# A graph layer's edge counting stage rebuilt: one-hots on two engines, no DRAM round trip at the start, weights split in four pieces

### What does this kernel compute?

```python
# edge_index = stack([src, dst]); _layernorm has eps 1e-5
def _L0_gnn_ref(x, edge_index, W, b):
    n = x.shape[0]
    loops = jnp.arange(n)
    src = concatenate([edge_index[0], loops]); dst = concatenate([edge_index[1], loops])
    deg = segment_sum(ones, dst, n)
    norm = rsqrt(deg)[src] * rsqrt(deg)[dst]
    h = x @ W
    return relu(segment_sum(h[src] * norm[:, None], dst, n) + b)
x = x + _L0_gnn_ref(_layernorm(x), edge_index, L0_gnn_W, L0_gnn_b)
x = x + _L0_ffn_ref(_layernorm(x)[None], ...)[0]     # gates of one step, hidden state zero
x = x + _L1_gnn_ref(_layernorm(x), src, dst, ...)    # two layers h @ W_self + mean @ W_neigh + b
x = x + _L1_ffn_ref(_layernorm(x)[None], ...)[0]     # eight experts, weighted by a thresholded softmax
```

### What was edited?

The window starts no longer go through DRAM: VectorE spreads the groups' minima and spans on diagonals, one matmul with ones adds them into a PSUM bank for all partitions, and the following operations read it there. Source blocks come from a multiplication and rounding, not from nine comparisons. x and the graph convolution's weights are loaded earlier. GpSimd makes `hot_p` of three groups in eight (one comparison for each chunk), ScalarE that of the other five, VectorE none. The normalized rows are written by ScalarE, which with VectorE also splits the graph convolution's weights, in eight pieces; GpSimd splits all other weights in four pieces each. The products run one tile behind the counting, not two. In-degrees come from four additions on the counts, the first with uint16 results, and not from one reduction.

```diff
+ROUND = 12582912.0
+PIECES = 4
...
+BY_POOL = (2, 5, 7)
+def on_pool(n):
+    return n % 8 in BY_POOL
+def by_pool(n):
+    return n // 8 * len(BY_POOL) + sum(b < n % 8 for b in BY_POOL)
 def by_scalar(n):
-    return n - n // 8
+    return n - by_pool(n)
 def build(nc, x, src_c, dst_c, dst_g, gcn_w, gcn_b, lstm_w, lstm_b, sage_wn, sage_ws, sage_b,
...
-            sp.dma_start(gdst[:], dst_g).then_inc(edges_in, 16)
+            sp.dma_start(gdst[:], dst_g).then_inc(groups_in, 16)
             move(src_i[:], src_c, edges_in)
             move(dst_i[:], dst_c, edges_in)
-            sp.wait_ge(stat_ready, 1)
-            with nc.allow_non_contiguous_dma(reason="160 numbers"):
-                for i, t in enumerate((gmin, gspan)):
-                    sp.dma_start(stat_d[i].rearrange("(a g) -> g a", a=2), t[:]).then_inc(stat_out, 16)
-            sp.wait_ge(stat_out, 32)
-            sp.dma_start(base_b[:], stat_d[0].partition_broadcast(P)).then_inc(stat_in, 16)
-            sp.dma_start(base_r[:], stat_d[0:1, :]).then_inc(stat_in, 16)
-            sp.dma_start(span_r[:], stat_d[1:2, :]).then_inc(stat_in, 16)
-            for t in range(TILES):
-                if t:
-                    sp.wait_ge(y_ready, t)
+            move(xin[0][:], x_t[0], x_landed)
+            for h in range(HALVES):
+                sp.dma_start(w_raw[h][:], gcn_w[:, h * HALF:(h + 1) * HALF].rearrange("(k p) n -> p k n", p=128))\
+                    .then_inc(gcn_w_landed[h], 16)
+            for t in range(1, TILES):
+                sp.wait_ge(y_ready, t)
                 move(xin[0][:], x_t[t], x_landed)
-                if t == 0:
-                    for h in range(HALVES):
-                        sp.dma_start(w_raw[h][:], gcn_w[:, h * HALF:(h + 1) * HALF].rearrange("(k p) n -> p k n", p=128))\
-                            .then_inc(gcn_w_landed[h], 16)
...
             def split(n, i):
-                nc.gpsimd.tensor_copy(w_hi[i][:], w_raw[i][:]).then_inc(w_hi_made, 1)
-                pool.wait_ge(w_hi_made, n + 1)
-                nc.gpsimd.tensor_tensor(out=w_lo[i][:], in0=w_raw[i][:], in1=w_hi[i][:].bitcast(F32),
-                                        op=ALU.subtract).then_inc(w_ready, 1)
+                for c in range(PIECES):
+                    k = slice(c * KC // PIECES, (c + 1) * KC // PIECES)
+                    nc.gpsimd.tensor_copy(w_hi[i][:, k], w_raw[i][:, k]).then_inc(w_hi_made, 1)
+                    pool.wait_ge(w_hi_made, PIECES * (n - N_LSTM) + c + 1)
+                    low = nc.gpsimd.tensor_tensor(out=w_lo[i][:, k], in0=w_raw[i][:, k], in1=w_hi[i][:, k].bitcast(F32),
+                                                  op=ALU.subtract)
+                low.then_inc(w_ready, 1)
             def weights(n, i, source, landed):
...
+            pool.wait_ge(rounds_ready, 1)
+            for n in range(GROUPS):
+                if on_pool(n):
+                    if n >= SLOTS:
+                        pool.wait_ge(hist_done, n - SLOTS + 1)
+                    for c in range(2):
+                        last = nc.gpsimd.tensor_scalar(hot_p[:, n % SLOTS, c, 0:P], iota[:, 0:P],
+                                                       src_p[:, 2 * n + c:2 * n + c + 1], None, ALU.is_equal)
+                    last.then_inc(hot_p_pooled, 1)
             pool.wait_ge(dmax_ready, 1)
             nc.gpsimd.partition_all_reduce(dmax_all[:], dmax[:], P, bass.bass_isa.ReduceOp.max).then_inc(dmax_done, 1)
...
                     act.wait_ge(p_full, 2 * t + 2)
                     act.activation(z_raw[:, t, h * HALF:(h + 1) * HALF], p_bank(t, h)[0:P, :], ACT.Copy).then_inc(p_free, 1)
+            def gcn_highs(c):
+                h, c = divmod(c, PIECES)
+                k = slice(c * KC // PIECES, (c + 1) * KC // PIECES)
+                act.wait_ge(gcn_w_landed[h], 16)
+                act.activation(w_hi[h][:, k], w_raw[h][:, k], ACT.Copy).then_inc(gcn_hi_made, 1)
             act.wait_ge(const_done, 2)
             act.activation(std[1][:], ones[:], ACT.Sqrt)
             act.wait_ge(rounds_ready, 1)
...
                 t, q = divmod(n, PER_TILE)
-                if n % 8 < 7:
+                if not on_pool(n):
                     m = by_scalar(n)
-                    after = n + 1 if n % 8 < 6 else n + 2
-                    if after < GROUPS:
-                        distances(after, m + 1)
+                    if m + 1 < len(mine):
+                        distances(mine[m + 1], m + 1)
                     one_hots(n, m)
-                if q == 2:
+                if q == 1:
                     act.wait_ge(var_ready, t + 1)
-                    act.activation(std[0][:], mv[0][:, 1:2], ACT.Sqrt).then_inc(std_ready, 1)
-                if q == 5 and t >= 3:
-                    z_rows(t - 3)
-                if q in (11, 12):
-                    g = q - 11
+                    act.activation(std[0][:], mv[0][:, 1:2], ACT.Sqrt, bias=eps[:]).then_inc(std_ready, 1)
+                if q == 3:
+                    act.wait_ge(shift_ready, t + 1)
+                    act.activation(yn[0][:], xin[0][:], ACT.Identity, scale=rstd[0][:], bias=shift[:]).then_inc(y_ready, 1)
+                if 4 <= n < 4 + 4 * PIECES and n % 2 == 0:
+                    gcn_highs((n - 4) // 2)
+                if q == 2 and t >= 2:
+                    z_rows(t - 2)
+                if q in (9, 10):
+                    g = q - 9
                     act.wait_ge(t_full, 2 * t + g + 1)
                     act.activation(xt_hi[:, t, 4 * g:4 * g + 4, :].rearrange("p k n -> p (k n)"),
                                    t_ps[g][:, 0:4 * P], ACT.Copy).then_inc(t_hi, 1)
-            for t in range(TILES - 3, TILES - 1):
-                z_rows(t)
+            z_rows(TILES - 2)
             act.wait_ge(dinv_sum, 1)
             act.activation(root[:], dinv[:], ACT.Sqrt).then_inc(dinv_root, 1)
...
-            dve.wait_ge(edges_in, 16 + 2 * LANDED)
+            dve.wait_ge(iota_done, 3)
+            V.tensor_scalar(ident[:], iota[:, 0:P], row_no[:], None, ALU.is_equal).then_inc(const_done, 1)
+            V.memset(ones[:], 1.0).then_inc(const_done, 1)
+            V.memset(eps[:], LN_EPS).then_inc(const_done, 1)
+            V.memset(ones80[:], 1.0).then_inc(const_done, 1)
+            dve.wait_ge(groups_in, 16)
             V.tensor_reduce(gmin[:], gdst[:], AX.X, ALU.min)
             step(V.tensor_reduce(gspan[:], gdst[:], AX.X, ALU.max))
             step(V.tensor_tensor(gspan[:], gspan[:], gmin[:], ALU.subtract))
-            dve.sem_inc(stat_ready, 1)
-            dve.wait_ge(iota_done, 3)
-            V.tensor_scalar(ident[:], iota[:, 0:P], row_no[:], None, ALU.is_equal).then_inc(const_done, 1)
-            V.memset(ones[:], 1.0).then_inc(const_done, 1)
+            dve.wait_ge(const_done, 4)
+            for i, stat in enumerate((gmin, gspan)):
+                for a in range(2):
+                    last = V.tensor_scalar(spread[:, i, a, :], ident[0:80, 0:80], stat[:, a:a + 1], None, ALU.mult)
+            last.then_inc(spread_ready, 1)
+            dve.wait_ge(edges_in, 2 * LANDED)
             step(V.tensor_copy(src_p[:], src_i[:]))
-            step(V.tensor_scalar(src_b[:], src_p[:], float(P), None, ALU.is_ge))
-            for b in range(2, TILES):
-                step(V.scalar_tensor_tensor(src_b[:], src_p[:], float(P * b), src_b[:], ALU.is_ge, ALU.add))
+            step(V.tensor_scalar(src_b[:], src_p[:], 1.0 / P, -0.496, ALU.mult, ALU.add))
+            step(V.tensor_scalar(src_b[:], src_b[:], ROUND, None, ALU.add))
+            step(V.tensor_scalar(src_b[:], src_b[:], -ROUND, None, ALU.add))
             V.scalar_tensor_tensor(src_p[:], src_b[:], float(-P), src_p[:], ALU.mult, ALU.add)
             step(V.tensor_copy(key[:], dst_i[:]))
             step(V.scalar_tensor_tensor(key[:], key[:], float(TILES), src_b[:], ALU.mult, ALU.add))
-            dve.wait_ge(stat_in, 48)
+            dve.wait_ge(base_done, 1)
             step(V.scalar_tensor_tensor(
-                key[:].rearrange("p (g c) -> p g c", c=2), base_b[:].unsqueeze(2).to_broadcast([P, GROUPS, 2]),
+                key[:].rearrange("p (g c) -> p g c", c=2), base_ps[0:P, 0:GROUPS].unsqueeze(2).to_broadcast([P, GROUPS, 2]),
                 float(-TILES), key[:].rearrange("p (g c) -> p g c", c=2), ALU.mult, ALU.add))
-            step(V.reduce_max(rnd[:, 0:1], span_r[:], AX.X))
+            V.tensor_copy(base_r[:], base_ps[0:1, 0:GROUPS])
+            step(V.reduce_max(rnd[:, 0:1], base_ps[0:1, GROUPS:2 * GROUPS], AX.X))
             step(V.tensor_scalar(over_r[:], steps_r[:], rnd[:, 0:1], 1.0, ALU.is_le, ALU.add, accum_out=rnd[:, 1:2]))
             step(V.tensor_copy(rnd_i[:], rnd[:, 1:2]))
...
             def beside(t, q):
-                if q == 1:
+                if q == 0:
                     dve.wait_ge(x_landed, LANDED * (t + 1))
                     V.bn_stats(bn[0][:, 0, :], xin[0][:, 0:HALF])
```

(86 more changed lines are left out.)

### What does the profiler show before the change?

The page is one execution under the profiler, slowest core; times in us unless marked ns, Lnnn a source line. Parts: engine busy times, 40 slices in busy tenths (PEclk is TensorE's granted clock), DMA queues, the critical chain, the costliest instruction groups (busy, mean ns, idle before and its releaser), DMA issues.

```text
span 2376.6 us, 24897 instructions
## 1 busy us (share of the span) xinstructions
PE 2247.9 (95%) x9830; PEld 1766.6 (74%) x9830; DVE 807.9 (34%) x1575; ACT 493.3 (21%) x829; POOL 441.8 (19%) x105
## 2 busy tenths in 40 slices
PE   1899798999998999999999989999999999999999
PEld 0677676777776777778777778757777777777777
DVE  7998556442356311222212258121111111111111
ACT  2896554211112220222212223000000000000000
POOL 5000202222222202202213002222222222222220
PEclk9999898999999999999999989969999999999999
DMA  3012344132144211234331350110110110000113
GB/s 97 27 36 62 104 118 115 47 93 74 40 118 122 83 54 54 80 82 115 102 100 59 84 146 1 36 36 36 36 35 35 35 35 35 35 35 35 35 35 86
DMA packets 56758, 154.30 MB, mean 65 GB/s; under 512 B 7165, under 2 KB 7622, under 8 KB 56538
## 3 DMA queue, kind: packets, MB, share of 16 engines
q1 hardware_dynamic: 40823, 90.10, 14.0%
q0 software_dynamic: 15840, 62.92, 7.7%
HBM read 124.27 MB, written 28.73 MB: 64 GB/s over the span
## 4 chain that ended last, share of the span: by engine, by line
PE 83%; DVE 8%; DMA 4%; issue 2%; ACT 2%; SPq 1%; DVEq 0%; ACTq 0%
PE ps L1060 68%; PE ps L1141 5%; PE ps L1143 5%; PE ps L1071 2%; PE ps L1256 1%; DVE hot_k L730 1%; DVE counts L739 1%; DMA xin<-x_d 1%; PE ps L1050 1%; ACT a_hi L577 1%; DMA xo<-x_d 1%; DVE xin L837 1%; PE ps L1173 1%; PE ps L1151 1%; DMA x_d<-xo 0%
## 5 line engine op out<-in xcount | busy, mean ns | idle before, releaser
L1060 PE MATMUL ps<-w_hi,xt_hi 128*125 128x512 f32 x2560 | 1029.9, 402 | 17.3 <-PE ps L1060 9.7
L1060 PE MATMUL ps<-w_lo,xt_hi 128*125 128x512 f32 x2560 | 1014.8, 396 | 0.0
L1060 PE MATMUL ps<-w_hi,xt_lo 128*125 128x512 f32 x2560 | 1013.4, 396 | 0.0
L1060 PEld LDWEIGHTS ps<-w_hi,xt_hi 128*125 128x125 f32 x2560 | 478.5, 187 | 141.6 <-issue 26.5
L1060 PEld LDWEIGHTS ps<-w_hi,xt_lo 128*125 128x125 f32 x2560 | 477.5, 187 | 121.0
L1060 PEld LDWEIGHTS ps<-w_lo,xt_hi 128*125 128x125 f32 x2560 | 477.6, 187 | 111.8
L1003 DVE SCALAR_TENSOR_TENSOR acc<-ps,lg,acc 125x512 f32<-125x512 f32 x160 | 120.2, 751 | 744.8 <-PE ps L1060 744.2
L468 POOL TENSOR_TENSOR w_lo<-w_raw,w_hi 128x4096 fp32r<-128x4096 f32 x31 | 282.7, 9119 | 9.7 <-issue 7.2
L466 POOL CAST w_hi<-w_raw 128x4096 fp32r<-128x4096 f32 x31 | 112.3, 3623 | 292.2 <-DMA w_raw<-expert_w 129.6
L1141 PE MATMUL ps<-z_hi,a_hi 125*125 125x512 f32 x400 | 158.5, 396 | 3.5 <-ACT a_hi L577 1.8
L577 ACT ACTIVATE a_hi<-a 125x1250 fp32r<-125x1250 uint16 x40 | 104.5, 2612 | 268.8 <-DMA a<-counts_d 268.8
(11 more groups left out here) (138 smaller groups left out, 1356.1 us busy)
## 6 DMA issues: line engine op xcount, KB each, us to landing
w_raw<-expert_w POOLq DMA_DIRECT2D x16, 2048.0 KB, 8.6
x_d<-xo SPq DMA_DIRECT2D x60, 240.0 KB
w_raw<-lstm_w POOLq DMA_DIRECT2D x6, 2048.0 KB, 10.0
a<-counts_d SPq DMA_DIRECT2D x40, 293.0 KB
xo<-x_d SPq DMA_DIRECT2D x40, 240.0 KB
xin<-x_d SPq DMA_DIRECT2D x18, 480.0 KB
w_raw<-sage_wn POOLq DMA_DIRECT2D x4, 2048.0 KB, 9.1
w_raw<-sage_ws POOLq DMA_DIRECT2D x4, 2048.0 KB, 12.2
```

The costliest lines, as they stand in the source:

```text
L1060: last = mm(dst[0:P, :], xt[:, t, k, :], w[i][:, k, :], start=k == 0 and n == 0, stop=k == KC - 1 and n == 2)
```

### How long did it take before?

| | us |
|---|---|
| median of 3 executions | 2375.66 (2371.2 to 2376.13) |
| profiled execution, its span | 2378.33, 2376.6 |
| PE busy | 2247.9 (95%) |
| DVE (VectorE) busy | 807.9 (34%) |
| ACT (ScalarE) busy | 493.3 (21%) |
| POOL (GpSimd) busy | 441.8 (19%) |
| busy in 20 to 40: PE, DVE, ACT, POOL | 3.33, 17.20, 9.25, 10.87 |
| busy in 120 to 180: PE, DVE, ACT, POOL | 56.47, 55.99, 56.15, 0.00 |
| DVE reduces the counts to in-degrees, from 218.28 on | 13.17 |
| POOL cast of a whole block of weights / its subtraction, mean | 3.623, 9.119 |

### What did the forecast say?

Counting mostly waits before 60 us, then VectorE, ScalarE and TensorE are all busy; behind it TensorE bounds the kernel. About 28 to 30 us by the scaled rows and perhaps 6 from stalls gave 2340 us, 2318 to 2362 in eight cases of ten.

### Did it help?

The edit saved 2.2% of the run time.

The changed kernel takes 2323.82 us (median of 4 executions, 2321.87 to 2324.51) against 2375.89 us before: ratio 0.9782, 95% interval 0.9766 to 0.9799.

| stretch | before, us | after, us | difference |
|---|---|---|---|
| to the start of counting | 23.6 | 12.9 | -10.7 |
| from there to the second tile's transposes | 49.7 | 33.5 | -16.2 |
| eight steady tiles | 136.9 | 132.0 | -4.9 |
| last tile and in-degrees, to the scaled rows | 27.0 | 24.2 | -2.8 |
| scaled rows to the end of the kernel | 2139.4 | 2119.4 | -20.0 |

What follows compares the result with a forecast made beforehand.

Steps and rivals of the forecast that it cites:

- The start: Before counting: without the round trip through DRAM, counting begins near 12 us instead of 23, a gain of 11 us.
- The first two tiles: Start of counting: with GpSimd's weight split moved to ScalarE and VectorE, they need about 45 us, not 57; 12 us gained.
- The steady tiles: Steady stretch of counting: VectorE's relief against one-hots held up by GpSimd's comparisons; 17 us per tile kept, no gain.
- The tail: End of counting: 11 us of products come back, in-degrees of some 12 us lie bare; a gain of about 5 us.
- several such stalls: On the chain: smaller pieces shorten VectorE's stalls beside GpSimd's splits, like 3.56 us for a 0.76 us operation; perhaps 6 us.
- The counter-case: Counting: GpSimd's comparisons stall VectorE's one-hots, a tile takes 21 us, ten lose 40 us; about 2381 us, slower at 0.05.

### Why was the prediction right, and where its sum was off?

The direction and the range held: 2340 us was forecast, 2318 to 2362, and 2323.8 us was measured. The sum held less well: it came to a gain of some 35 us, and 52 us were gained, with three terms too small and one too large. **The main cause of the gain of 52 us is that GpSimd's long operations on weights no longer hold VectorE up for long where VectorE is on the chain.** Two runs show it, each with one part of the change alone in the kernel before: the first split of weights moved to ScalarE and VectorE gave 13.1 us (2360.52 against 2373.63), and GpSimd's later splits in four pieces gave 16.4 us (2357.25). The rest is the shorter start and a smaller gain in the steady and last tiles.

- *The start: 11 us by dropping the round trip through DRAM.* Right: counting begins at 12.9 us and not at 23.6, 10.7 us earlier. It stands on the two traces; no run put the round trip back alone.
- *The first two tiles: 12 us, since the split leaves GpSimd.* Right in its mechanism and low in size: 16.2 us. The prediction took 3.57 us as the longest that a one-hot of 0.28 us lasts beside GpSimd's split, and the split as lasting from about 26 to 56 us; in the same trace a one-hot lasts some 8.6 us, to the end of an 8.81 us subtraction, and the split runs from 29.1 to 54.4 us. With this split alone moved, the second tile's transposes come at 57.0 us and not at 73.3.
- *The steady tiles: no gain.* It was 4.9 us over eight tiles (136.9 to 132.0). The sum took VectorE's relief and GpSimd's disturbance as equal. The disturbance is next to nothing, 0.286 us for a one-hot and not 0.281. What the comparisons buy is ScalarE's time: with the row one-hots shared between ScalarE and VectorE as before, none on GpSimd, and all else changed, a tile went to 17.9 us, ScalarE busy 136.63 of 143.30 us, and the kernel took 2336.47 us.
- *The tail: 5 us.* It was 2.8 (27.0 to 24.2). The in-degrees lie bare, as forecast: the four additions take 10.9 us in a row (4.08 + 3.69 + 1.55 + 1.56).
- *Behind the counting stage: "several such stalls", perhaps 6 us.* This is the mis-sized term: 20.0 us (2139.4 to 2119.4). With the pieces alone in the kernel before, the same stretch took 2119.2 us and the kernel 16.4 us less; with the pieces undone in the changed kernel the stretch took 2136.0 us and the kernel 16.9 us more (2340.74). One stall was read, 3.56 us for an operation that takes 0.76, and the others were guessed. The chain before has ten of them behind the counting stage, 1.5 to 7.4 us too long each, 38 us in all; the chain after has four, 7 us in all. So the chain lost 31 us of stalls and the kernel at most 20: adding them up gives too much. The largest, a product that took 8.12 us for 0.70, is an example: beside the kernel with the pieces alone, the kernel before is 10.8 us late just before it (682.00 against 671.24) and still 10.8 us late at the next loaded rows (730.71 against 719.92).
- *The counter-case: GpSimd's comparisons hold up VectorE's one-hots in every tile, and the kernel ends near 2381 us.* It didn't happen, though a comparison lasts 0.632 us and comes 12 times in a tile of 16.5 us. The waits were not short, they were hardly there: in the eight steady tiles, 112 one-hots began while a comparison was under way and took 0.296 us on average, 0.391 at most; the 145 others took 0.278.

Why pieces help though GpSimd works longer with them: a block takes 4 x (1.097 + 2.435) = 14.1 us, against 3.623 + 9.119 = 12.7. A VectorE operation that is held ends with GpSimd's: in the kernel before, each of the 22 behind the counting stage that took at least 0.6 us too long ended 0.03 to 0.56 us after an operation of GpSimd. In pieces, the longer of GpSimd's two operations lasts 2.435 us on average and not 9.119, so less is left to wait for. The Trainium skill, page "SBUF — State Buffer", section "Who interferes with whom", gives the rule behind it: whichever of the two engines' instructions issues first has the shared pair of ports for its whole length, and the other fully blocks. By that rule the length of GpSimd's instruction is the price, not its load, and for the splits the trace agrees: with the pieces alone, GpSimd's busy time rose from 441.8 to 478.6 us while VectorE's fell from 807.9 to 775.8. For GpSimd's comparisons it doesn't agree: the one-hots that began beside them did not wait for their end (0.296 us on average). TensorE, 95% busy over the span, pays in part where each tile's loading and normalizing must pass VectorE before its products: among its waits, those for normalized rows fell from 20.8 us (14.5 + 6.3) to 12.3 (7.1 + 5.2).

What stays open: why the comparisons hold nothing up, when the splits do; and which of TensorE's other waits give the rest of the 20 us. The part behind the counting stage is 3.4 us shorter (2136.0 us) even with the pieces undone; that may be no effect of the change, since executions of the kernel before lie up to 7 us apart (2371.2 to 2378.33).

### What carries over to other kernels?

Where a cheap VectorE operation shows a duration of several microseconds, look at what GpSimd was doing until the moment it ended; if the ends agree, cut GpSimd's operation or move it, whatever its share of the span. Before sizing such a change, add up every stretched operation on the chain, and take the sum as the most that can come back: here 38 us, of which 16 to 20 did. Not every operation of GpSimd holds VectorE up: 120 short comparisons ran beside it in a stage in which the other engines were full, and its one-hot took 0.286 us instead of 0.281. Try them alone, as here, before you count a price for them.

### What did the runs show of the hardware that was not expected?

An operation's size says nothing on this wait: 125 x 8 numbers took 6.62 us, while 125 x 512 from PSUM passed in 0.75 us beside the same subtraction. Where the input lies and what is done with it did: in the kernel before, of the VectorE operations that began at least 1 us before the end of one of GpSimd's casts or subtractions, the 69 that read PSUM, the 11 statistics and maxima along rows and the 8 on one number a row took their usual time, and the 28 others, all from SBUF to SBUF, were held. A memset by GpSimd does it too: in the changed kernel the first VectorE operation, 125 x 125, took 5.40 us from 1.84 us on, beside a memset of 5.40 us from 1.76 us on, and it now heads the chain. Splitting an operation of GpSimd in four cost 11% of its time (14.1 against 12.7 us). Of the four additions on the counts, the one with 6250 results a row took 4.08 us, and the next, with 2500, took 3.69 us.
